# Reordering the first sequence's keys and values, and a GpSimd sum, in an attention and FFN kernel

## What was changed

In the first sequence, TensorE makes the keys of tiles 0 and 1, then the values of tile 0, then transposes tiles 2 and 3, then makes the values of tile 1, and then runs the beta sum's matmul. Tile 2 uses banks 4 and 5 and tile 3 banks 0 and 1. The up projection then waits for the bias adds of tile 2, whose banks it takes over. GpSimd's sums of beta wait until VectorE has split all eight pieces. VectorE subtracts the transposed tiles 2 and 3 ahead of the bias, and makes the first chunk's `hid_lo` before the products of tile 3, and the second's in the place of the first. Later sequences keep their order.

```diff
+        def kv_bank(r, j, first):
+            if first and r >= 2:
+                return banks[4 + j] if r == 2 else banks[j]
+            return banks[2 * (r % 2) + j]
+        def kv_turn(r, j, first):
+            return 2 * j + r + 1 if first and r < 2 else 2 * r + j + 1
...
+            pool.wait_ge(piece_lo, 2 * K)
             for n in range(K):
                 sum_beta(0, n)
...
-                    dve.wait_ge(kv_mm, b * (2 * R) + (2 * r + j + 1))
+                    dve.wait_ge(kv_mm, b * (2 * R) + kv_turn(r, j, first))
...
-                    if first and r == 1:
-                        transposed_lo(2, banks[4])
-                        transposed_lo(3, banks[5])
-                    biased(base, b, r)
+                    biased(base, b, r, first)
                     if r:
                         accumulate(base, b, r - 1)
+                    if first and r == R - 1:
+                        hidden_lo(b, 0)
                     products(base, b, r)
                 for c in range(H):
-                    hidden_lo(b, c)
+                    if first and c == 0:
+                        hidden_lo(b, 1)
+                    elif not (first and c == 1):
+                        hidden_lo(b, c)
...
             normalise(2)
             normalise(3)
+            transposed_lo(2, banks[4])
+            transposed_lo(3, banks[5])
...
+            def key_or_value(b, r, j, first):
+                s = slice(r * P, (r + 1) * P)
+                if first:
+                    pe.wait_ge(zt_set, r + 1)
+                    if r == 2 and j == 1:
+                        pe.wait_ge(zt_set, R)
+                    if r == 3:
+                        pe.wait_ge(kv_biased, j + 1)
...
+            def keys_values(b, first):
+                if first:
+                    key_or_value(b, 0, 0, first)
+                    key_or_value(b, 1, 0, first)
+                    key_or_value(b, 0, 1, first)
+                    for t in (2, 3):
+                        pe.wait_ge(z_set, t + 1)
+                        pe.wait_ge(zt_set, t - 1)
+                        transposes(t, banks[2 + t])
+                    key_or_value(b, 1, 1, first)
+                    beta_value()
+                for r in range(2 if first else 0, R):
+                    for j in range(2):
+                        key_or_value(b, r, j, first)
...
                 if first:
                     pe.wait_ge(bias_kv_set, 2)
+                    pe.wait_ge(kv_biased, 2 * R - 2)
```

More of the change, by code:

```diff
@@ L579, in piece, with biased @@
                                                op0=ALU.mult, op1=ALU.subtract).then_inc(piece_lo, 1)
-            def biased(base, b, r):
+            def biased(base, b, r, first):
                 landed(base, count[0])
                 for j, dst in enumerate((kb, vb)):
-                    dve.wait_ge(kv_mm, b * (2 * R) + (2 * r + j + 1))
+                    dve.wait_ge(kv_mm, b * (2 * R) + kv_turn(r, j, first))
                     if r:
@@ L589, in biased @@
                         dve.wait_ge(prod_set, b * R + r)
-                    nc.vector.tensor_tensor(dst[:], banks[2 * (r % 2) + j][:], bias_kv[:, j, :],
+                    nc.vector.tensor_tensor(dst[:], kv_bank(r, j, first)[:], bias_kv[:, j, :],
                                             ALU.add).then_inc(kv_biased, 1)
@@ L823, in bias_query @@
                 last.then_inc(bias_q_mm, 1)
-            def keys_values(b, r, first):
+            def key_or_value(b, r, j, first):
                 s = slice(r * P, (r + 1) * P)
@@ L829, in keys_values @@
                     pe.wait_ge(zt_set, r + 1)
-                elif r == 0:
+                    if r == 2 and j == 1:
+                        pe.wait_ge(zt_set, R)
+                    if r == 3:
+                        pe.wait_ge(kv_biased, j + 1)
+                elif r == 0 and j == 0:
                     pe.wait_ge(zt_set, b * K + K)
                     pe.wait_ge(ffn_read, b * R)
[L833 to L848, removed]
@@ new lines, in key_or_value @@
+                elif r >= 2:
+                    pe.wait_ge(kv_biased, b * (2 * R) + (2 * (r - 2) + j + 1))
+                for k in range(K):
+                    if first and r == 0:
+                        pe.wait_ge(piece_lo, j * K + (k + 1))
+                    last = three_pass(kv_bank(r, j, first)[:], zt_hi[:, k, s], zt_lo[:, k, s],
+                                      win_hi[:, j, k, :], win_lo[:, j, k, :], k)
+                last.then_inc(kv_mm, 1)
+            def keys_values(b, first):
[12 more added lines that the diff above has]
+                        key_or_value(b, r, j, first)
@@ L881, in sequence @@
             def sequence(b, first, last):
-                for r in range(R):
-                    keys_values(b, r, first)
+                keys_values(b, first)
                 if first:
                     pe.wait_ge(bias_kv_set, 2)
+                    pe.wait_ge(kv_biased, 2 * R - 2)
                 else:
```

## The computation

```
xn = layernorm(x)
# attention branch
Q, K, V = split(layernorm(xn, gamma, beta) @ W_in + b_in)
K, V = rotary(K), rotary(V)
A = 0.5 * sum_rows(K/|K| * V/|V|) + 0.5
attn = (A * Q) @ W_out + b_out + xn
# FFN branch
hidden = relu(xn @ sign(up).T * up_scale)            # 512 -> 2048
ffn = hidden @ sign(down).T * down_scale * output_scale
out = x + attn + ffn
```

## The kernel as it stood

| what | before |
|---|---|
| median of 3 runs | 851.69 us |
| profiled execution, its time and its span | 851.02 us, 849.2 us |
| TensorE (PE) busy | 833.7 us (98%) |
| VectorE (DVE) busy | 509.3 us (60%) |
| ScalarE (ACT) busy | 302.9 us (36%) |
| GpSimd (POOL) busy | 115.1 us (14%) |
| first matmul of keys | 13.21 us |
| first matmul of the up projection | 38.51 us |

### One profiled run, no edit

How to read it: one execution, slowest core, us unless ns; L and a number is a source line. 1 busy time by engine, 2 the same in 40 slices (tenths; PEclk the granted TensorE clock), 3 DMA queues, 4 the chain that set the end, 5 groups by cost and what they waited for, 6 DMA issues and landing times.

```text
span 849.2 us, 10972 instructions
## 1 busy us (share of the span) xinstructions
PE 833.7 (98%) x3682; PEld 686.5 (81%) x3682; DVE 509.3 (60%) x990; ACT 302.9 (36%) x563; POOL 115.1 (14%) x142
## 2 busy tenths in 40 slices
PE   6999799999999999999999999999999999999998
PEld 4888588888888888888888888888888888888886
DVE  7955765657466574746748366484664756556323
ACT  3765132432334332433323334143331432324322
POOL 5376002100030000400013000120002200021000
PEclk9999999999999999999999999999999999999999
DMA  7555303100121002110040100400004100010001
GB/s 275 174 179 165 103 26 124 50 26 1 49 99 49 25 0 94 54 49 25 0 148 0 49 25 0 148 25 25 25 6 142 49 2 23 34 66 1 1 1 49
DMA packets 27524, 50.70 MB, mean 60 GB/s; under 512 B 3952, under 2 KB 4080, under 8 KB 27504
## 3 DMA queue, kind: packets, MB, share of 16 engines
q1 hardware_dynamic: 27504, 50.45, 17.5%
HBM read 42.02 MB, written 8.42 MB: 59 GB/s over the span
## 4 chain that ended last, share of the span: by engine, by line
PE 93%; DVE 4%; DMA 2%; SPq 0%; issue 0%; ACT 0%; DVEq 0%; ACTq 0%
PE bank L794 13%; PE bank L795 13%; PE bank L796 13%; PE bank L858 13%; PE bank L859 13%; PE bank L869 13%; PE bank L870 13%; DMA res<-in_x 1%; DVE win_lo L576 1%; PE bank L878 1%; DMA res<-in_w_in 0%; SPq L193 0%; DVE xz L559 0%; DVE xz L558 0%; DVE res L654 0%
## 5 line engine op out<-in xcount | busy, mean ns | idle before, releaser
L869 PE MATMUL bank<-down_sign,hid_hi 128*128 128x512 f32 x512 | 199.8, 390 | 5.7 <-DVE hid_lo L645 5.7
L858 PE MATMUL bank<-zt_hi,up_sign 128*128 128x512 f32 x512 | 200.2, 391 | 0.0
L870 PE MATMUL bank<-down_sign,hid_lo 128*128 128x512 f32 x512 | 199.6, 390 | 0.0
L859 PE MATMUL bank<-zt_lo,up_sign 128*128 128x512 f32 x512 | 199.3, 389 | 0.0
L430 ACT ACTIVATE full<-bank,uscale_c 128x512 f32<-128x512 f32 x128 | 88.2, 689 | 243.4 <-PE bank L859 238.2
L645 DVE TENSOR_TENSOR hid_lo<-full,hid_hi 128x512 fp32r<-128x512 f32 x128 | 89.4, 704 | 134.6 <-ACT hid_hi L431 134.6
L869 PEld LDWEIGHTS bank<-down_sign,hid_hi 128*128 128x128 f32 x512 | 96.1, 188 | 27.0 <-DVE hid_lo L645 7.0
L870 PEld LDWEIGHTS bank<-down_sign,hid_lo 128*128 128x128 f32 x512 | 96.2, 188 | 20.0
L858 PEld LDWEIGHTS bank<-zt_hi,up_sign 128*128 128x128 f32 x512 | 96.2, 188 | 19.7
L859 PEld LDWEIGHTS bank<-zt_lo,up_sign 128*128 128x128 f32 x512 | 96.1, 188 | 19.8
L794 PE MATMUL bank<-win_hi,zt_hi 128*128 128x512 f32 x256 | 100.8, 394 | 0.3 <-DVE zt_lo L569 0.3
(11 more groups left out here) (116 smaller groups left out, 1031.1 us busy)
## 6 DMA issues: line engine op xcount, KB each, us to landing
res<-in_x SPq DMA_DIRECT2D x8, 1024.0 KB, 7.4
out<-res SPq DMA_DIRECT2D x32, 256.0 KB, 2.0
xz<-in_x_cols SPq DMA_DIRECT2D x7, 1024.0 KB, 5.6
xz<-in_up SPq DMA_DIRECT2D x16, 256.0 KB, 3.9
xz<-in_down SPq DMA_DIRECT2D x16, 256.0 KB, 3.8
kvb<-in_x SPq DMA_DIRECT2D x14, 256.0 KB, 2.8
kvb<-row_scales SPq DMA_DIRECT2D x7, 512.0 KB, 3.6
res<-in_w_in SPq DMA_DIRECT2D x8, 256.0 KB, 4.8
```

What stands on the lines that cost most here:

```text
L858: mm(bank[:], up_sign[:, c, k, :], zt_hi[:, k, :], start=(k == 0), stop=False)
L859: last = mm(bank[:], up_sign[:, c, k, :], zt_lo[:, k, :], start=False, stop=(k == K - 1))
L869: mm(banks[r][:], hid_hi[:, c % HID_SLOTS, s], down_sign[:, c, :], start=(c == 0), stop=False)
L870: last = mm(banks[r][:], hid_lo[:, c % HID_SLOTS, s], down_sign[:, c, :], start=False, stop=(c == H - 1))
```

## On the chip

The edit cost 0.64% of the run time.

The changed kernel takes 855.5 us (median of 5 runs, 855.03 to 859.33) against 851.69 us (median of 5 runs, 848.96 to 852.12): a ratio of 1.0064, 95% interval 1.0037 to 1.0091. It is slower by 0.64%. The profiled execution took 855.46 us with a span of 853.7 us; the span before was 849.2 us.

What follows compares the result with a forecast made beforehand. TensorE was taken to bound the kernel where the change acts, 13.2 to 38.5 us. Terms -0.7 + 1 + 0.5 made +0.8 us on a median of 851.69; the forecast was 852.0 us, range 848.8 to 855.5.

Steps and rivals of the forecast that it cites:

- 0.42 us of idle time to give: First sequence's keys and values, 13.2 to 38.5 us: TensorE idles 0.42 us in the first stretch, nothing in the second.
- the direct gain of 0.7 us: Reordering TensorE's first stretch gains at most its idle time plus some tenths for slow first matmuls after pauses: 0.7 us.
- The sum: Net change of the whole kernel: -0.7 + 1 + 0.5 = +0.8 us, on a median of 851.69.
- the statistics of tiles 2 and 3 begin 2 us earlier: With GpSimd out of the way of VectorE's value splits, these statistics begin at about 16.5 instead of 18.4 us.
- the sums beside them cost VectorE nothing: GpSimd's moved beta sums keep their old 9.8 us, ending near 25 or 26; no slowdown of VectorE was counted.
- TensorE reaches beta's matmul at 25 us and waits up to 1 us for the sums: TensorE gets to the matmul adding beta's sums at about 25 us and waits there up to 1 us.
- the bias adds 3 us later: VectorE's bias add, begun at 23.23, begins at 26 to 27; 1.28 us comes back through two earlier splits of z.
- the first low part of the hidden layer done near 44.5: The first hid_lo, which ended at 43.43, overtakes one product of 0.68 us and ends near 44.5.
- a wait of 1 us: TensorE, starting up projections near 38, wants the first hid_lo near 43.4 and waits about 1 us.
- the idle time between 94 and 106 us shifts along: TensorE's 4.86 us of idle time there hangs on statistics following its own progress; it shifts and does not shrink.
- The rival named for a slower end: Later bias adds delay combine, row loads and sign pieces; ScalarE starves, TensorE loses clock: about 857 us; slower by over 0.5%: 0.11.

## Review

### Why the prediction was wrong

The main cause of the slower time: the change puts GpSimd's sums of beta beside VectorE's chain of small steps between the statistics and the normalising of tiles 2 and 3. Six of these 15 steps are held until the GpSimd instruction beside them ends: a step on 2 numbers a partition grew from 0.17 to 1.22 us, and the stretch of them from 2.66 (19.74 to 22.40) to 6.46 us (17.10 to 23.56). TensorE, which now asks for these tiles at 20.94 us, waits 3.13 us for them, and behind that wait runs at the lower of its two clocks. Values of tile 1, beta's matmul and the bias adds stand in order behind it. That beta's matmul stands behind the values of tile 1 is the second part: with it moved ahead of them the bias adds began at 28.19 instead of 31.30 us. With the sums cut to 8 of 512 columns and the rest of the change kept, the ratio went from 1.0064 (1.0037 to 1.0091) to 1.0007 (0.9995 to 1.0018).

Point by point:

- **Right for the kernel before: TensorE bounds the stretch, with 0.42 us of idle time to give. Not shown: the direct gain of 0.7 us.** After the change TensorE is idle there for 3.13 us, so no such gain can be read. The keys did begin 1.02 us earlier (12.19 instead of 13.21), but with only beta's matmul moved they began at 12.69, so part of that varies between executions.
- **The sum.** Its terms were -0.7 for the direct gain, and 1 and 0.5 that it ties to no step (two waits of TensorE were put at up to 1 and about 1 us). They make 0.8, which on 851.69 is 852.5 and not the 852.0 that was forecast. The measured 855.5 is at the upper end of the stated range, and slower by over 0.5% had a chance of 0.11.
- **Wrong, and the step that failed: the statistics of tiles 2 and 3 begin 2 us earlier, and the sums beside them cost VectorE nothing.** They did begin earlier, at 15.79 instead of 18.43 us, a little more than forecast. But the normalising that follows them began at 23.48 instead of 22.32 us, and TensorE, which was to reach beta's matmul without a stop, waited 3.13 us for it. The prediction moved the sums to the very time of this chain and carried over only the sums' own length. The profile before held the warning: while the sums ran beside them, two value splits on VectorE took 1.77 and 1.18 us; after the change, with GpSimd idle, they took 0.74 each. VectorE's stretch of splits gained some 2.4 us by the move (9.70 to 15.79 against 9.89 to 18.43 in all), and the small steps lost 3.8. The Trainium skill's page "SBUF — State Buffer", section "Who interferes with whom", says that VectorE and GpSimd share a port pair, that an instruction in one of VectorE's two-port modes, or with two SBUF inputs while GpSimd reads SBUF, contends for it, and that the later one blocks fully. By that rule a step that contends, however small, is held until the GpSimd instruction that it meets ends; this case's trace agrees for the six held steps, which end within 0.02 us of GpSimd's (18.92 and 18.90, 23.36 and 23.35). In which mode a step ran no trace shows.
- **Wrong: TensorE reaches beta's matmul at 25 us and waits up to 1 us for the sums.** The sums ended at 23.35, earlier than the forecast 25 to 26, because they ran faster in their new place (7.4 instead of 9.8 us). The matmul ran at 29.31, since in program order it stands behind the transposes, which waited 3.13 us, and the values of tile 1, which began at the low clock. In the same order but with the sums cut, where the transposes waited for nothing, it ran at 24.30: the 25 held only without the wait. With only that matmul moved ahead of the values of tile 1 the bias adds began at 28.19 instead of 31.30 us, and the wait before the first down projection was gone.
- **Undersized: the bias adds 3 us later, the first low part of the hidden layer done near 44.5, a wait of 1 us.** Measured: the first tile's bias add began at 31.30 instead of 24.75 us, 6.55 later (the step ahead of it that the prediction timed, beta's outcome added into the bias, ended at 31.05 instead of 24.51), the low part ended at 49.00, and TensorE waited 2.42 us for it, after an up projection that began at 41.09 and not near 38. The first down projection is 5.16 us late.
- **Missing: the clock.** In the 3.10 us from 24.10 to 27.20, behind the wait, the granted clock is 0.50, that is 1.2 GHz instead of 2.4, and consecutive matmuls stand 0.42 us apart instead of 0.23.
- **Half right: the idle time between 94 and 106 us shifts along.** It shrank from 4.86 to 3.78 us (the waits for the last low parts from three, 5.69 us, to two, 3.78). Of the 1.91 us that came back about 0.7 stayed: the first down projection was 5.16 us late, and VectorE takes up the second sequence 4.44 us late (133.66 against 129.22). The rest went while TensorE's mean granted clock from 94 to 112 us was 0.81 instead of 0.91. Behind that the distance stays: the whole span is 4.5 us longer.
- **The rival named for a slower end had the wrong mechanism.** It was that later bias adds delay the combine and the row and sign loads behind it, until ScalarE starves and TensorE stalls, with 857 us. The first delay came: the combine (which puts the sums of the four tiles together) ended at 55.55 instead of 48.69 us. But ScalarE's waits for sign pieces, up to 4.73 us at a time, are no longer than before (up to 5.29), and TensorE has no idle time at all from 50 to 94 us. With the first sequence's order of low parts put back, the combine ended 1.44 us earlier and the ratio was 1.0052 (1.0039 to 1.0066), not clearly apart from 1.0064.

With the sums put back to their old time alone the ratio was 1.0040 (1.0027 to 1.0054), with beta's matmul moved alone 1.0041 (1.0025 to 1.0056), with both 1.0018 (1.0007 to 1.0030). By these times the two places weigh alike, and of the three only the ratio with both put back is clear of the changed kernel's. That the sums' place weighs more rests on the run with the sums cut and on the profiled executions: there the second sequence began 3.53 us earlier than in the changed kernel with the sums put back, 0.91 us with the matmul moved, 3.73 us with both. A profile is one execution, though: the one with the sums put back, 851.96 us, is the fastest of its eight, whose median is 853.43. Why the others were slower stays open, and so does what makes the 0.18% that stays with both put back; in that trace TensorE still waits 1.43 us for the normalised tile and 0.80 us ahead of the first down projection.

### What to carry to other kernels

When work moves on GpSimd, look at what VectorE does in its new place, not only at what it frees in the old: here a chain of tiny dependent steps lost more (3.80 us) than a few long instructions had (some 2.4 us), because a step of 0.15 us was held for up to a whole GpSimd instruction (1.24 us). Then follow the held result to the first matmul that needs it, and check what stands behind that matmul in TensorE's program order; a small matmul that starts another engine's long chain belongs ahead of work that can wait (here its move alone brought the first down projection 2.50 us forward, though the time did not fall by a clear amount).

### What the runs showed that was not expected

- GpSimd's sums took 7.39 us beside VectorE's small steps (15.96 to 23.35) and 9.81 us beside its splits (9.85 to 19.66): beside the splits both engines were slower (a split took up to 1.77 us instead of 0.74), beside the small steps only VectorE was.
- Behind the wait of 3.13 us the granted clock was 0.50 from 24.10 to 27.20. The wait of 2.42 us that began at 46.7 us in the same execution was not followed by a drop (1.00 from 47 to 51 us), while one of 2.29 us with the sums cut down was (0.57 from 44 to 48 us).
